# A graph network's two gather loops redesigned, with the attention's sums placed right behind its look-ups

### Which function is being tuned?

```python
# graph attention (8 heads of 32)
h = (x @ W).reshape(n, HEADS, OUT_C)
e = leaky_relu(sum(h * attn_l, -1)[src] + sum(h * attn_r, -1)[dst], 0.2)
ex = exp(e - segment_max(e, dst)[dst])
alpha = ex / segment_sum(ex, dst)[dst]
out = segment_sum(h[src] * alpha[:, :, None], dst) + bias
# gated mix
gate = sigmoid(gelu(layernorm(x) @ Wg1 + bg1) @ Wg2 + bg2)
mix = (q @ context) * gate @ Wproj + bproj
# relational layer (16 relations)
agg = segment_sum(x[src], dst * 16 + etype) / max(cnt, 1)
out = einsum('nri,rio->no', agg, einsum('rb,bio->rio', comp, basis)) + x @ root + bias
```

### What does the change do?

Both loops get a new order and new buffers. The indices of all groups stay in SBUF; SyncE now reports landed groups and frees ring slots. The transposed one-hot is no longer made by transposes and a copy: a bf16 matmul spreads the destinations of a group over the partitions (`spread_nodes`) and VectorE compares them from PSUM. One-hots, look-ups and maxima are in float32. In the attention the messages have one buffer (two before) and so have their sums; TensorE's step is: spread of t+3, look-ups of t+2, sums of t, transpose of scores of t+4, maxima of t+3, transpose back. Every wait of a step is on the same value, t + BASE, and the first `sem_inc`s of an engine set how many steps it may lag. Outside the loops: the gate is a Tanh of half the argument, one bias matmul of two goes, one pass of layer-norm statistics goes, and the wait for filling the experts' rows is moved to the first expert stage. The core of the diff (the loops' old lines are in the kernel above and are left out):

```diff
+def report_groups(nc, z, block, k, gathered, ready, room, freed, start, flags=None, flagged=None):
     @block.sync
     def _(sp):
+        def flags_of(batch):
+            lo = batch * G * P
+            hi = min(lo + G * P, z.NGT * P)
+            half = (batch % 2) * G * P
+            sp.dma_start(flags[:, half:half + hi - lo], k.start_dram[:, lo:hi]).then_inc(flagged[batch % 2], 16)
+        batches = -(-z.NGT // G)
+        if flags is not None:
+            sp.wait_ge(k.started, 16 * HEADS * z.ROWS)
+            for batch in range(min(2, batches)):
+                flags_of(batch)
+        for g in range(z.NGT):
+            if flags is not None and g % G == 0:
+                sp.wait_ge(flagged[g // G % 2], 16 * (g // G // 2 + 1))
+            sp.wait_ge(gathered[g % R], 16 * G * (g // R + 1))
+            sp.sem_inc(ready, 1)
+            past = g - LAG
+            if past >= 0:
+                pair = sp.value_load(k.last_pair[0:1, past:past + 1], min_val=1, max_val=z.T)
+                sp.wait_ge(freed, pair + start)
+                sp.sem_inc(room, 1)
...
+def gather_groups(nc, z, block, k, table, rows, ring, gathered, room, go):
     @block.gpsimd
     def _(p):
+        for g in range(z.NGT):
+            if g >= R:
+                p.wait_ge(room, g - R + 1)
             p.sem_inc(go, 1)
             for j in range(G):
+                p.indirect_dma_start(ring[:, (g % R) * G + j, :], None, table,
+                                     bass.IndirectOffsetOnAxis(ap=rows[:, g * G + j:g * G + j + 1], axis=0)
+                                     ).then_inc(gathered[g % R], 16)
...
+def numbers(nc, k, sem, psN):
+    with nc.Block() as block:
+        @block.tensor
+        def _(pe):
+            pe.matmul(psN[:, 0:P], k.ones[0:1, :], k.iota[0:1, :], start=True, stop=True)
...
+def spread_nodes(pe, k, psB, g, half):
+    return pe.matmul(psB[:, half * 512:(half + 1) * 512], k.pick[:, ds(g % 64, 1)].to_broadcast([P, P]),
+                     k.node_rows[:, ds(g // 64 * GE + half * 512, 512)], start=True, stop=True)
...
+                act.sem_inc(weights, BASE - 1)
                 def step(t, u, group):
                     early = isinstance(t, int)
+                    now = t + BASE if early else act.snap(t + BASE)
                     if not early or t + 1 >= 0:
+                        act.wait_ge(args, now)
+                        act.nop()
+                        act.activation(w[:, (u + 1) % 2, :, :], arg[:, (u + 1) % 2, :, :], ACT.Exp).then_inc(weights, 1)
+                    act.wait_ge(ready, group + 1)
+                    if not early or now > 0:
+                        act.wait_ge(turned, now)
+                    act.nop()
+                    act.activation(sta[:], ring[:, ds(slot(group), G), HC1:HROW], ACT.Identity, bias=k.least[:, 1:2]
+                                   ).then_inc(staged, 1)
...
+                pe.sem_inc(back, BASE - 4)
+                pe.sem_inc(summed, BASE)
+                pe.sem_inc(spread, BASE - 4)
+                def step(t, u, group, block_no):
+                    early = isinstance(t, int)
+                    now = t + BASE if early else pe.snap(t + BASE)
+                    n2, n3 = (not early or t + q >= 0 for q in (2, 3))
+                    if n3:
+                        pe.wait_ge(spent, now)
+                        spread_nodes(pe, k, psB, group(3), 0)
+                        spread_nodes(pe, k, psB, group(3), 1).then_inc(spread, 1)
+                    if n2:
+                        pe.wait_ge(shifts, now)
+                        for j in range(G):
+                            pe.matmul(psL_v[:, j, :], hot_t[:, u % 2, j * P:(j + 1) * P],
+                                      k.a12[:, ds(block_no(2) * A2, A2)], start=True, stop=True)
+                    if not early or t >= 0:
+                        pe.wait_ge(messages, now)
+                        for j in range(G):
+                            o = pe.matmul(psS[:, 0:MROW], hot[:, u, j, :], msg[:, j, :], start=j == 0, stop=j == G - 1)
+                        o.then_inc(summed, 1)
+                    if n3 and not n2:
+                        pe.wait_ge(marked, now)
+                    pe.wait_ge(staged, now)
                     pe.sem_inc(pe_go, 1)
+                    pe.transpose(psI[0:GH, 0:P], sta[:].rearrange("p j h -> p (j h)"), k.ident[:]).then_inc(turned, 1)
+                    if n3:
+                        pe.wait_ge(marked, now)
+                        for j in range(G):
+                            pe.matmul(psX_v[:, j, :], hot[:, (u + 3) % U, j, :], ends[:, j, :], start=True, stop=True)
+                    pe.wait_ge(scanned, now)
                     pe.sem_inc(pe_go, 1)
...
+                v.sem_inc(spent, BASE - 3)
+                v.sem_inc(shifts, BASE - 3)
+                v.sem_inc(marked, BASE - 4)
+                v.sem_inc(args, BASE - 2)
+                v.sem_inc(messages, BASE - 1)
...
+                    now = t + BASE if early else v.snap(t + BASE)
+                    n0, n1, n2, n3 = (not early or t + q >= 0 for q in (0, 1, 2, 3))
+                    before = not early or t >= 1
+                    s1, s2 = (u + 1) % 2, u % 2
+                    if n2:
+                        tops = k.a12[:, ds(block_no(2) * A2, A2)]
+                    if n3:
+                        v.wait_ge(back, now)
+                        v.tensor_tensor(ends[:], psQ_v, k.last[:, ds(group(3) * G, G)].unsqueeze(2).to_broadcast(
+                            [P, G, HEADS]), ALU.mult)
+                    if n1:
+                        v.tensor_tensor(both[:, s1, 0, 0:G, :], ring[:, ds(slot(group(1)), G), HC1:HROW],
+                                        psL_v[:, :, HEADS:], ALU.add)
+                        v.tensor_copy(both[:, s1, 1, 0:G, :], psL_v[:, :, 0:HEADS])
+                    if n2:
+                        v.tensor_reduce(red[:], psX_v.rearrange("p j h -> p h j"), AX.X, ALU.max)
+                    v.drain()
+                    if n1:
+                        v.scalar_tensor_tensor(bent[:], both[:, s1, :, :, :], SLOPE, both[:, s1, :, :, :], ALU.mult,
+                                               ALU.max)
+                    if n2:
+                        v.scalar_tensor_tensor(both[:, s2, 1, G, :], red[:], k.least[:, 0:1], tops[:, HEADS:], ALU.add,
+                                               ALU.add)
+                    if before:
+                        fade(t - 1, u + 1, block_no(-1))
+                    v.drain()
+                    if n1:
+                        v.tensor_tensor(arg[:, s1, :, :], bent[:, 0, :, :], bent[:, 1, :, :], ALU.subtract).then_inc(args, 1)
+                    if n2:
+                        v.tensor_tensor(both[:, s2, 0, G, :], tops[:, 0:HEADS], both[:, s2, 1, G, :], ALU.min)
+                        v.tensor_tensor(tops[:, 0:HEADS], tops[:, 0:HEADS], both[:, s2, 1, G, :], ALU.max
+                                        ).then_inc(shifts, 1)
+                    if n0:
+                        v.wait_ge(summed, now)
+                    if n3:
+                        v.scalar_tensor_tensor(
+                            hot[:, (u + 3) % U, :, :], iota, k.pair_node[:, ds(t + 3, 1)],
+                            k.dstf[:, ds(group(3) * G, G)].unsqueeze(2).to_broadcast([P, G, P]), ALU.add, ALU.is_equal
+                        ).then_inc(marked, 1)
+                    if n0:
+                        if before:
+                            add_up(t - 1, block_no(-1))
+                        g = group(0)
+                        v.tensor_tensor(msg[:, :, HC1:], psN[:, 0:REL].unsqueeze(1).to_broadcast([P, G, REL]),
+                                        k.etf[:, ds(g * G, G)].unsqueeze(2).to_broadcast([P, G, REL]), ALU.is_equal)
+                        v.wait_ge(weights, now)
+                        v.scalar_tensor_tensor(
+                            msg[:, :, 0:HC1].rearrange("p j (h w) -> p j h w", w=HW),
+                            w[:, u % 2, 0:G, :].unsqueeze(3).to_broadcast([P, G, HEADS, HW]), MOST,
+                            ring[:, ds(slot(g), G), 0:HC1].rearrange("p j (h w) -> p j h w", w=HW),
+                            ALU.min, ALU.mult).then_inc(messages, 1)
+                    v.wait_ge(turned, now)
+                    v.tensor_tensor_scan(scan[:], flags[:, ds((group(4) % (2 * G)) * P, P)], psI[0:GH, 0:P], -BIG,
+                                         ALU.add, ALU.max).then_inc(scanned, 1)
+                    if n3:
+                        v.wait_ge(spread, now)
+                        v.tensor_scalar(hot_t[:, (u + 3) % 2, :], psB[:], k.pair_node[:, ds(t + 3, 1)], k.place[:, 0:1],
+                                        ALU.subtract, ALU.is_equal).then_inc(spent, 1)
...
+                pe.sem_inc(looked, BASE - 2)
+                pe.sem_inc(summed, BASE)
+                pe.sem_inc(spread, BASE - 4)
+                def step(t, u, group, block_no, mine):
```

(111 more changed lines are left out.)

545 lines of the change are left out of this document (168 added, 377 removed).

### Where does the old version spend its time?

One profiled execution on the slowest core, in us unless ns is written; L12 is line 12 of the kernel. 1 busy time (PEld: TensorE's weight loads), 2 busy tenths in 40 slices (PEclk: granted clock), 3 DMA queues, 4 the chain that ended last, 5 costly groups with the idle time before them and its releaser, 6 DMA issues. The chain is left out here.

```text
span 8151.3 us, 142531 instructions
## 1 busy us (share of the span) xinstructions
PE 6111.6 (75%) x35938; PEld 4588.3 (56%) x35939; DVE 3967.9 (49%) x10933; ACT 2056.2 (25%) x4033; POOL 3881.0 (48%) x3655
## 2 busy tenths in 40 slices
PE   1678477777777777639927999968888888888494
PEld 1556355555555555426613444447777777777363
DVE  3321377777777777743353111154444444444443
ACT  0256223232222323224412222211111111111131
POOL 0000377777777777422220000027777777777233
PEclk9966688888888888759968999988888888888597
DMA  4000233333333333322311222213333333333244
GB/s 149 29 2 0 82 92 95 95 95 96 95 93 96 95 95 95 86 94 94 96 58 72 104 107 108 103 39 103 103 102 103 103 103 103 103 103 99 76 133 124
DMA packets 396510, 738.39 MB, mean 91 GB/s; under 512 B 143871, under 2 KB 263969, under 8 KB 383137
## 3 DMA queue, kind: packets, MB, share of 16 engines
q0 software_dynamic: 174720, 490.64, 21.6%
q1 hardware_dynamic: 221728, 247.11, 9.1%
HBM read 558.25 MB, written 193.82 MB: 92 GB/s over the span
## 5 line engine op out<-in xcount | busy, mean ns | idle before, releaser
L789 POOL DMA_INDIRECT ga_ring<-h_dram,ga_idx x1624 | 1908.3, 1175 | 1463.9 <-DMA ga_starts<-start_dram 968.4
L789 POOL DMA_INDIRECT rg_ring<-y_dram,rg_idx x1624 | 1588.0, 978 | 1754.6 <-DMA rg_idx<-src_rel 1260.0
L1110 PE MATMUL ga_psS<-ga_msg,ga_hot_f 128*128 128x280 f32 x4032 | 1301.4, 488 | 367.4 <-DVE ga_msg L1147 267.9
L1328 PE MATMUL rg_psS<-rg_ring,rg_onehot 128*128 x4032 | 1138.8, 445 | 297.5 <-POOLq L795 297.1
L1110 PEld LDWEIGHTS ga_psS<-ga_msg,ga_hot_f 128*128 128x128 f32 x4032 | 933.6, 238 | 672.7 <-issue 411.7
L1328 PEld LDWEIGHTS rg_psS<-rg_ring,rg_onehot 128*128 128x128 f32 x4032 | 890.6, 227 | 461.0 <-issue 308.6
L1296 ACT COPY rg_onehot_t<-rg_psT 128x512 f32<-128x512 f32 x508 | 272.7, 589 | 1828.3 <-PE rg_psT L1310 1828.3
L1493 PE MATMUL rr_psY<-rr_wr,rr_xt 128*128 128x512 f32 x1568 | 686.0, 595 | 0.0
L1147 DVE SCALAR_TENSOR_TENSOR ga_msg<-ga_w,ga_ring 128x2112 f32<-128x2112 f32 x252 | 592.9, 2353 | 22.3 <-ACT ga_w L1042 22.3
L1493 PEld LDWEIGHTS rr_psY<-rr_wr,rr_xt 128*128 128x128 f32 x1568 | 293.9, 190 | 367.8 <-issue 367.8
L1172 DVE TENSOR_SCALAR ga_hot_b<-iota_b,pair_node,dstf 128x128 bf16<-128x128 bf16 x2040 | 482.5, 327 | 3.0 <-issue 3.0
(11 more groups left out here) (312 smaller groups left out, 8571.6 us busy)
## 6 DMA issues: line engine op xcount, KB each, us to landing
y_dram<-rr_y SPq DMA_DIRECT2D x98, 1024.0 KB, 3.8
f_x<-xg_dram SPq DMA_DIRECT2D x224, 128.0 KB, 2.1
yg_dram<-f_y SPq DMA_DIRECT2D x224, 128.0 KB
ga_starts<-start_dram SPq DMA_DIRECT2D x1624, 4.0 KB
ga_ring<-h_dram,ga_idx POOLq DMA_INDIRECT x1624
rg_ring<-y_dram,rg_idx POOLq DMA_INDIRECT x1624
xg_dram<-x SPq DMA_DIRECT2D x2, 6272.0 KB
f_w<-L_ffn_W SPq DMA_DIRECT2D x16, 512.0 KB
```

The costliest lines, as they stand in the source:

```text
L789: p.indirect_dma_start(ring[:, s * G + j, :], None, table, bass.IndirectOffsetOnAxis(ap=idx[:, s, j:j + 1], axis=0)).then_inc(gathered[s], 16)
L1110: o = pe.matmul(psS[:, u % 2, 0:MROW], hot_f[:, u % 2, j, :], msg[:, u % 2, j, :], start=j == 0, stop=j == G - 1)
L1328: o = pe.matmul(psS[:, 0:C], onehot[:, u, j, :], ring[:, ds((g % R) * G + j, 1), :], start=j == 0, stop=j == G - 1)
```

### What were the times without the change?

| what | us |
|---|---|
| median of 3 runs (range) | 8154.02 (8152.36 to 8160.32) |
| the profiled execution, and its span | 8153.06, 8151.3 |
| busy: TensorE, VectorE, ScalarE, GpSimd | 6111.6, 3967.9, 2056.2, 3881.0 |
| 1100 to 2200 us (attention loop): TensorE, VectorE, GpSimd busy; clock | 838.15, 863.72, 859.53; 0.82 |
| 6600 to 7400 us (relation loop): TensorE, VectorE, GpSimd busy; clock | 688.13, 363.36, 609.71; 0.88 |

### What happened to the run time?

New time over old: 1.1318, so slower.

| | before | after |
|---|---|---|
| median (lowest to highest), us | 8157.47 (8150.74 to 8160.32) | 9232.98 (9226.45 to 9233.88) |
| ratio to before, 95% interval | 1 | 1.1318 (1.1306 to 1.1331) |
| span of the profiled execution, us | 8151.3 | 9228.2 |
| busy: TensorE, VectorE, ScalarE, GpSimd | 6111.6, 3967.9, 2056.2, 3881.0 | 7074.5, 4206.2, 1095.3, 3456.2 |

What follows compares the result with a forecast made beforehand. GpSimd's gathers were taken to bound both loops before; the attention then becomes a ring through VectorE and TensorE. 8154 + 1210 for the attention - 150 for smaller changes gives about 9,200 us, range 8870 to 9500.

Steps and rivals of the forecast that it cites:

- GpSimd's gathers: Both loops before: indirect DMAs bound them more than arithmetic; attention 2,395 us or 9.5 us a pair, relation loop 8.3.
- The sum of the ring: Attention after: nearly all steps on VectorE and TensorE add up, 14.3 us a pair, 3,610 us against 2,395.
- the short operations: Attention, VectorE: eight to ten short operations in three drained rounds, 2.1 us a pair.
- Sums: Attention, TensorE: sums of the messages take 5.2 us a pair, from 1289.8 / 249.
- one-hot to end of messages: Attention, VectorE: float32 one-hot 1.3 us, adding up and relation mask 0.6, messages 2.35.
- the transposes and hand-overs: Attention: transpose 0.3 us, transpose back 0.3 and hand-overs between engines 0.3, each added to the pair.
- the single message buffer: Attention: VectorE may not write messages of t before sums of t-1 are done; TensorE can't sum before they are written.
- the scan behind a transpose that stands behind the sums: Attention: VectorE's scan waits for a transpose queued behind TensorE's sums, with maxima, transpose back and next short operations after.
- The relation loop: Keeps its gathers at 8.3 us a pair; TensorE's 6.9 us and VectorE's some 5 stay under, so no gain.
- 150 us of savings: Smaller changes: fewer table loads and bias matmuls in the mix, one pass of statistics, fill off the setup's path; perhaps 150 us.
- a step of slack in the semaphores: Attention: sums and messages overlap, loop stays with the gathers, near 8,000 us; strongest way to end not slower (faster 0.05).
- a granted clock that falls in TensorE's pauses: TensorE's clock drops when it pauses, bringing 9,500 us or more; no chance of its own given.

### Why the prediction held, and where single steps of it missed

**The main cause.** The change puts the attention's two engines into a ring: short operations, one-hot and messages on VectorE, sums, transpose, maxima and transpose back on TensorE, each waiting for the one ahead, because TensorE's queue has the tiny transpose that the scan waits for behind the long sums. A pair takes 14.58 us in place of 9.78, 1,205 us over 251 steps, which is more than the whole loss of 1,076 us. The proof is one edit: with transpose, maxima and transpose back put ahead of the sums, and every instruction and buffer kept, the kernel took 8334 us and not 9233. The clock does not explain it, as the sums took 5.96 us a pair there and 5.83 here. Doubling the 2.35 us messages operation added 729 us (93 of them in the sums, at a lower clock) although VectorE idles 1583.6 us at the scan; leaving half of the look-ups out, which run beside VectorE, changed nothing (9240 us).

**What bounded the loop before.** The prediction named GpSimd's gathers, 9.5 us a pair, more than the arithmetic. With half of the sums left out, the kernel before stayed at 8162 us against 8159, so TensorE did not hold it. VectorE was as busy as GpSimd there (863.72 and 859.53 us of 1100), and no run takes work from it. But the trace speaks for GpSimd: from 1000 to 3700 us all of its 527.6 us idle are issue (478.4) and waits for DMAs (49.2), none for a free slot of the ring, which a slower VectorE would have caused. The size was off: measured were 9.78 us a pair. The prediction added 478.4 us, the issue time of the 1,566 gathers in its row, to 1,624 gathers, and left the waits for DMAs out; the same row gives (1848.0 + 527.6) / 1566 x 1624 = 2,464 us, or 9.78 a pair.

**The sum of the ring.** Forecast 14.3 us (the terms as listed give 14.35), measured 14.58. Of its terms, the short operations (2.05 us against 2.1), maxima (1.85 against 1.9) and messages were sized well. Sums were put at 5.2 us and took 1469.2 / 252 = 5.8: the clock granted in the loop was 0.73 and not 0.82. A term was put at nothing: once in four pairs VectorE idled 1.75 us in "issue" behind the transpose back, probably the restart of the unrolled loop, 70.3 us in 158 pairs or 0.44 us a pair. Against these stand terms that were put too high: one-hot to end of messages at 4.25 took 4.10, and the transposes and hand-overs overlapped in part with their neighbours. The attention's look-ups were left out of the sum, as work that runs beside VectorE. That held, but barely: in the pair shown they took 3.54 us and not the 1.86 of the relation loop's, as TensorE comes to them from a pause and they ran at a granted clock of 0.51, and they ended 0.35 us ahead of the messages.

**Which wait closes the ring.** The prediction named two: the single message buffer, and the scan behind a transpose that stands behind the sums. Of the two, only the second ends idle time of VectorE in the trace. The first became the binding one (705.5 us at the one-hot between 1000 and 3300 us) only when the second was taken away, and the loop then took 10.98 us. With transpose and maxima alone ahead of the sums, the transpose back still behind them, just 202 us came back: all of the chain has to leave the place behind the sums.

**The relation loop.** "I expect no gain there" missed: it is 52.6 us shorter. It is held by the gathers before and after, as forecast, but one gather takes 946 ns in place of 978 (1588.0 against 1535.8 us for 1,624), which is the whole difference. All gathers into the ring, before and after:

```profile
L789 POOL DMA_INDIRECT rg_ring<-y_dram,rg_idx x1624: 942/946/1965, 5448.5 to 7530.2; - x181
```

```profile
L824 POOL DMA_INDIRECT rg_ring<-y_dram,src_at x1624: 942/946/959, 6575.1 to 8604.3; - x181
```

**How near the number came, and by what luck.** The attention was forecast 1,210 us longer and came 1,205 us longer, though both loops were put 0.28 us a pair too low, 9.5 for 9.78 and 14.3 for 14.58: the two misses, some 70 us each, cancel. 150 us of savings were forecast outside the loops, and 82.5 less 6.5 came, so that term was mis-sized by half; the relation loop's 52.6 us made up most of it by chance. Of the three sources named, the mix gave it: its loop ran from 458.1 to 871.3 us before and from 452.9 to 793.5 after, 72.6 us less, with 48 table loads of 1283 ns in place of 122. The mix starts only 5.2 us earlier, though a pass of statistics went: the setup did not gain by the moved wait for the fill, as the first normalised rows are written at 148.5 us after and at 134.5 before.

**The rivals.** The first (a step of slack in the semaphores, 8,000 us) did not occur. The sums and most of VectorE's work overlap only once the transposes and maxima stand ahead of the sums, and the kernel then took 8334 us. The second (a granted clock that falls in TensorE's pauses, 9,500 us or more) occurred in part: the clock in the loop fell from 0.82 to 0.73, and the sums took 5.83 us a pair where they had taken 5.18 before, about 164 us in all. The look-ups, which lost most by it, were hidden behind VectorE's work, so the price put on this rival was too high.

### What carries over to other kernels?

When two in-order engines exchange work in a loop, write down for each engine what stands ahead of the instruction that releases the other. A tiny operation (here a transpose of 0.27 us) behind a long one turns a pipeline into a relay; with it ahead, the same single buffers left 10.98 us a pair in place of 14.58. Idle time of an engine is not slack until a doubled operation has been absorbed by it. And an experiment that thins TensorE's work must be read with its clock.

### What did the runs show of the hardware?

**TensorE's granted clock went through both levels within one pair.** In the changed kernel (stretches: look-ups, the gap to the sums, sums, transpose with maxima):

```profile
2402.80:2406.34 3.54, 3.54 (x16) 3.44 (x16) 3.54 (x4) 0.00 (x0) 0.53 (x1) 0.51 0.28 75
2406.34:2406.74 0.40, 0.01 (x2) 0.01 (x1) 0.34 (x1) 0.00 (x0) 0.00 (x0) 0.50 0.00 0
2406.74:2412.00 5.26, 5.26 (x16) 4.01 (x17) 0.00 (x0) 0.00 (x0) 3.56 (x4) 0.72 0.26 65
2412.07:2414.20 2.13, 2.13 (x19) 2.00 (x17) 1.65 (x2) 0.35 (x1) 1.52 (x3) 1.00 0.41 104
```

The look-ups ran at 0.51 of full speed, the lower of the two levels (1.2 GHz), after 1.47 us without a matmul and a pair in which TensorE had waited for VectorE; the maxima behind 5.3 us of sums ran at 1.00 (2.4 GHz). With the transposes ahead of the sums, the look-ups follow the sums without a pause: 16 records took 1.85 us and not 3.54. The loop's clock rose from 0.73 to 0.81 with that order, but the sums, which the ring waits for, took 5.96 us a pair and not less than 5.83, so what the order gave back was overlap and not clock. And with half of the sums left out the clock fell to 0.55, and the eight records that stayed took 4.10 us. The Trainium skill, "TensorE: Matmul & The Clock Gate", part 1, describes a gate with these two levels that is set by how busy the engine has been; the traces agree.

**Gathers took longer beside a VectorE operation with two SBUF inputs, and did not with one input in PSUM.** Before, an indirect DMA that met the messages operation took up to 3139 ns where the median is 946, and of the 246 gathers over 1000 ns all but one ran beside a messages operation; after, where the weights come from PSUM and the operation is as long, none took over 1111 ns. One such meeting in the kernel before:

```profile
2402.72 2.35 DVE L1147 SCALAR_TENSOR_TENSOR ga_msg<-ga_w,ga_ring 128x2112 f32<-128x2112 f32 x1
...
2403.38 2.52 POOL L789 DMA_INDIRECT ga_ring<-h_dram,ga_idx  x1 [0.30 <-issue]
...
2406.20 0.95 POOL L789 DMA_INDIRECT ga_ring<-h_dram,ga_idx  x1 [0.30 <-issue]
```

The gather begun at 2403.38 ended 0.8 us behind the messages (2405.07). In the attention the difference was 1908.3 - 1535.7 = 373 us of GpSimd's time, which the ring of waits hid; in the relation loop, where the one-hot operations read PSUM now, it was probably the 52 us, too. No run changed the place of the operand alone, so the cause is read from the traces, not tested. The Trainium skill, "SBUF — State Buffer", section "Who interferes with whom", says that a VectorE instruction with two SBUF inputs contends with a GpSimd instruction that reads SBUF; an indirect DMA takes its indices from there, and the trace agrees with its 2.52 us against 0.95.
